# Cross-attention and mixture of experts: the bias and the gate weight of an expert tile change engines, and the pad lookup moves into the expert stage

## The edit

The bias is no longer multiplied by the weight on ScalarE ahead of the matmuls' result (`gate_bias`). VectorE adds the bias to the result (`copy_y`), and ScalarE scales the sum one step later in its stream (`scale_y`). GpSimd issues the add of a tile two steps later in its stream. Two router steps of the last batch stand one tile later. The pad marks lie in `gate` and no longer in `qhat`; they are made at tiles 12 to 14 and looked up after tile 15, not between the last keys and queries. `plan_rest` has four parts at tiles 9 to 12, behind `copy_y`; it had seven at tiles 8 to 14, ahead of it. SyncE writes the padding rows ahead of three tiles, not four.

```diff
-        START += [("K", "", 1), ("L", "", 3)] + tiles(6) + [("K", "", 2)] + tiles(7) + [("K", "", 3)]
-        for m in range(8, M_ALL):
-            START += tiles(m)
+        START += [("K", "", 1)] + tiles(6) + [("L", "", 3)] + tiles(7) + [("K", "", 2)] + tiles(8) + [("K", "", 3)]
+        for m in range(9, M_ALL):
+            START += tiles(m) + ([("C", "", 0)] if m == M0 - 2 else [])
...
-                pool.wait_ge(MOE["y_copied"], mth(m))
+                pool.wait_ge(y_scaled, m + 1)
...
-                    if i == M0:
+                    if i == M0 + 2:
                         pool.wait_ge(planned, 2)
-                    add_rows(i)
+                    if i >= 2:
+                        add_rows(i - 2)
                 elif step == "K":
                     scatter(last, i)
+            add_rows(M_ALL - 2)
+            add_rows(M_ALL - 1)
...
-                        if b is LAST and i == 0:
-                            act.wait_ge(pads_found, 1)
                         act.wait_ge(SEMS["q"], nth("q", b, i))
...
-            def gate_bias(m):
-                e = act.value_load(tile_expert[0:1, m:m + 1], min_val=0, max_val=E - 1)
...
-                act.wait_ge(paid, m + 1)
-                if m >= YS:
-                    act.wait_ge(added[m % YS], 16 * (m // YS + 1))
-                nc.scalar.activation(y_sb[m % YS], be_all[:, bass.ds(e, 1), :].rearrange("p a d -> p (a d)"), ACT.Identity,
-                                     scale=w_sel[:, m % (2 * YS):m % (2 * YS) + 1]).then_inc(bias_gated, 1)
+            def scale_y(m):
+                act.wait_ge(MOE["y_copied"], mth(m))
+                nc.scalar.activation(y_sb[m % YS], y_sb[m % YS], ACT.Identity, scale=w_sel[:, m % (2 * YS):m % (2 * YS) + 1]).then_inc(y_scaled, 1)
...
                 elif step == "M":
-                    gate_bias(i)
+                    if i >= 1:
+                        scale_y(i - 1)
...
-                    elif step == "KV" and b == B - 1 and i in (4, 5, 6):
-                        next(marking, None)
...
-            find_pads(kvb[1])
             queries(B - 1, plan_full(khat[:, 0, :]))
 
             def copy_y(m):
 
                 dve.wait_ge(MOE["m_done"], mth(m))
-                dve.wait_ge(bias_gated, m + 1)
-                nc.vector.scalar_tensor_tensor(y_sb[m % YS], pj[m % 2][:, :], w_sel[:, m % (2 * YS):m % (2 * YS) + 1], y_sb[m % YS],
-                                               ALU.mult, ALU.add).then_inc(MOE["y_copied"], 1)
...
+                if m >= YS:
+                    dve.wait_ge(added[m % YS], 16 * (m // YS + 1))
+                nc.vector.tensor_tensor(y_sb[m % YS], pj[m % 2][:, :], be_all[:, bass.ds(chosen[m], 1), :].rearrange("p a d -> p (a d)"), ALU.add).then_inc(MOE["y_copied"], 1)
...
                 elif step == "M":
-                    if i >= 8:
+                    copy_y(i)
+                    if 9 <= i < 13:
                         next(planning, None)
-                    copy_y(i)
+                    if 12 <= i < 15:
+                        next(marking, None)
...
+                elif step == "C":
+                    find_pads(pj[2])
...
-            pads_of(kvb[1])
             queries(B - 1)
...
+                elif step == "C":
+                    pe.wait_ge(pads_marked, 2)
+                    pe.wait_ge(SEMS["ranked"], nth("ranked", LAST, 2))
+                    for t in range(2):
+                        for e in range(E):
+                            last = nc.tensor.matmul(pj[2][:, t * E + e:t * E + e + 1], marks[:, t, e, :], token_b[:, t:t + 1],
+                                                    start=True, stop=True, skip_group_check=True)
+                    last.then_inc(pads_found, 1)
```

More of the change, by code:

```diff
@@ L186, in xattn_moe_kernel @@
         kvb = [stack.enter_context(nc.psum_tensor(f"kvb{i}", [P, D], F32)) for i in range(2)]
-        marks = qhat[:, :, :].rearrange("p t d -> p (t d)").bitcast(BF16)[:, 0:2 * E * P].rearrange("p (t e c) -> p t e c", t=2, e=E)
+        marks = gate[:, :, :].rearrange("p t d -> p (t d)").bitcast(BF16)[:, 0:2 * E * P].rearrange("p (t e c) -> p t e c", t=2, e=E)
         late_z = [a[:, :].rearrange("p (k c) -> p k c", k=KT) for a in kvb]
@@ L197, in xattn_moe_kernel @@
         scattered = [sem(f"scattered{i}") for i in range(TT)]
-        act_passed = sem("act_passed")
         padded, ends_known, spared = sem("padded"), sem("ends_known"), sem("spared")
@@ L201, in xattn_moe_kernel @@
         added = [sem(f"added{i}") for i in range(YS)]
-        paid, bias_gated = sem("paid"), sem("bias_gated")
+        paid, y_scaled = sem("paid"), sem("y_scaled")
         kept, pads_marked, pads_found = sem("kept"), sem("pads_marked"), sem("pads_found")
@@ L399, in _ @@
             load_halves(7)
-            for m in range(XS + 5, M0 - 4):
+            for m in range(XS + 5, M0 - 3):
                 load_tile(m)
             sp.wait_ge(ends_known, 1)
-            for m in range(M0 - 4, M0):
-                for e in range(2 * (m - M0 + 4), 2 * (m - M0 + 4) + 2):
+            for m in range(M0 - 3, M0):
+                for e in range(3 * (m - M0 + 3), min(3 * (m - M0 + 4), E)):
                     row = sp.value_load(pad_row[0:1, e:e + 1], min_val=0, max_val=E * ROWS - P)
@@ L774, in _ @@
                 elif step == "M":
-                    gate_bias(i)
+                    if i >= 1:
+                        scale_y(i - 1)
                 elif step == "L":
                     exp_gap(LAST, i)
+            scale_y(M_ALL - 1)
         @block.vector
@@ L1052, in plan_rest @@
                 link(nc.vector.tensor_scalar(last_t[:, :], last_t[:, :], 1.0, float(M1), ALU.mult, ALU.subtract))
-                yield
                 link(nc.vector.tensor_scalar(iota_r[:, :], iota_t[:, :], last_t[:, 0:1], None, ALU.add))
@@ L1057, in plan_rest @@
                 link(nc.vector.tensor_tensor(shift_e[:, :], shift_e[:, :], nt[:, 0:E], ALU.subtract))
+                yield
                 link(nc.vector.tensor_scalar(bound, used[:, 1:1 + E], float(P), float(P - 1), ALU.mult, ALU.add))
@@ L1099, in mark_pads @@
                 tokens = token[:, :].rearrange("p (t e) -> p t e", e=1).broadcast_to((P, 2, E))
-                others = tile_b[:, 0:E]
-                link(nc.vector.tensor_scalar(others, early_run[:, :], -1.0, float(2 * P), ALU.mult, ALU.add))
-                link(nc.vector.tensor_tensor(member_place[:, :, :], early[:, :, :], over(others, 2), ALU.add))
+                link(nc.vector.tensor_scalar(early_run[:, :], early_run[:, :], -1.0, float(2 * P), ALU.mult, ALU.add))
+                link(nc.vector.tensor_tensor(member_place[:, :, :], early[:, :, :], over(early_run[:, :], 2), ALU.add))
                 link(nc.vector.tensor_tensor(early[:, :, :], tokens, early[:, :, :], ALU.subtract))
@@ L1106, in mark_pads @@
                 link(nc.vector.tensor_tensor(list_place[:, :, :], list_place[:, :, :], member_place[:, :, :], ALU.add))
+                dve.wait_ge(x2_stored, 16 * B + 16)
                 yield
@@ L1126, in _ @@
             dve.wait_ge(consts, N_CONSTS)
-            marking = mark_pads()
             keys(0, None)
@@ L1138, in copy_y @@
                 dve.wait_ge(MOE["m_done"], mth(m))
-                dve.wait_ge(bias_gated, m + 1)
-                nc.vector.scalar_tensor_tensor(y_sb[m % YS], pj[m % 2][:, :], w_sel[:, m % (2 * YS):m % (2 * YS) + 1], y_sb[m % YS],
-                                               ALU.mult, ALU.add).then_inc(MOE["y_copied"], 1)
-            planning = plan_rest(bias[:, :])
+                if m < 3:
+                    dve.wait_ge(be_loaded, dve.value_load(bias_due[0:1, m:m + 1], min_val=0, max_val=16 * TT) + 16)
+                    passed()
+                if m == 3:
+                    dve.wait_ge(be_loaded, 16 * (1 + TT))
+                if m >= YS:
+                    dve.wait_ge(added[m % YS], 16 * (m // YS + 1))
+                nc.vector.tensor_tensor(y_sb[m % YS], pj[m % 2][:, :], be_all[:, bass.ds(chosen[m], 1), :].rearrange("p a d -> p (a d)"), ALU.add).then_inc(MOE["y_copied"], 1)
+            planning, marking = plan_rest(bias[:, :]), mark_pads()
             for step, kind, i in START:
@@ L1250, in keys @@
                         last.then_inc(SEMS["kv"], 1)
[L1252 to L1258, removed]
             def turn_m(m):
```

## The computation

```python
# x (4, 512, 512), ctx (4, 1024, 512); 16 heads of 32; 8 experts, top 2
q, k = fmap(layernorm(x) @ Wq.T), fmap(ctx @ Wk.T)      # fmap(u) = u + 1 if u > 0 else exp(u)
attn = (q @ (k.T @ v)) / (q @ k.sum(rows) + 1e-6)       # per head
x = x + (attn * sigmoid(layernorm(x) @ Wg.T + bg)) @ Wo.T
z = layernorm(x)
w, sel = top_k(z @ Wr, 2); w = softmax(w)
for e in range(8):
    x = x + gate[..., e:e+1] * (z @ We[e] + be[e])
```

## The kernel as it stood

| | before |
|---|---|
| median of 3 runs | 573.33 us (572.88 to 577.64) |
| the profiled execution | 573.33 us, span 571.8 us |
| granted TensorE clock, mean | 0.977 |
| PE busy | 524.0 us (92%) |
| DVE busy | 312.1 us (55%) |
| ACT busy | 209.1 us (37%) |
| POOL busy | 202.9 us (35%) |
| DMA | 95.58 MB, mean 167 GB/s |
| chain that ended last | PE 61%, DMA 24%, issue 5%, DVE 3% |

### One profiled run, no edit

One profiled execution on the slowest core, in us unless ns is written; L12 is line 12 of the kernel. 1 busy time (PEld: TensorE's weight loads), 2 busy tenths in 40 slices (PEclk: granted clock), 3 DMA queues, 4 the chain that ended last, 5 costly groups with the idle time before them and its releaser, 6 DMA issues.

```text
span 571.8 us, 12311 instructions
## 1 busy us (share of the span) xinstructions
PE 524.0 (92%) x4096; PEld 424.7 (74%) x4096; DVE 312.1 (55%) x947; ACT 209.1 (37%) x372; POOL 202.9 (35%) x229
## 2 busy tenths in 40 slices
PE   6889999999999999999999999899988799978970
PEld 4667788887777888787888878688766677866850
DVE  4384248557435746733673666577675684524530
ACT  5455432434532243353224335222432233313320
POOL 8341543403543040363314134001235533434442
PEclk9999999999999999999999999899998899999995
DMA  8922355433345062345307114774997989757774
GB/s 259 406 95 77 145 174 194 161 134 111 118 180 189 1 221 76 114 155 190 138 0 257 53 68 172 295 271 184 348 361 196 278 183 186 147 119 134 147 93 56
DMA packets 35226, 95.58 MB, mean 167 GB/s; under 512 B 3792, under 2 KB 3792, under 8 KB 34144
## 3 DMA queue, kind: packets, MB, share of 16 engines
q0 software_dynamic: 14672, 43.03, 28.8%
q1 hardware_dynamic: 19200, 49.39, 24.5%
q10 hardware_dynamic: 1296, 2.40, 1.1%
HBM read 53.81 MB, written 40.99 MB: 166 GB/s over the span
## 4 chain that ended last, share of the span: by engine, by line
PE 61%; DMA 24%; issue 5%; DVE 3%; POOLq 2%; POOL 2%; SPq 1%; another core or an unknown queue 1%; ACT 0%; DVEq 0%; ACTq 0%
PE pj L1189 17%; PE pj L1191 17%; PE pj L1190 17%; DMA out_dram<-khat,out_idx 9%; DMA out_dram<-buf,out_idx 6%; PE tp L1181 5%; DMA R<-we_halves 5%; DMA wraw<-in_x_dram 3%; PE pj L1284 3%; PE kvb L1248 2%; POOL out_dram L605 1%; DMA wraw<-in_L_xattn_Wkv_dram 1%; POOLq L599 1%; PE pj L1198 1%; POOLq L600 1%
## 5 line engine op out<-in xcount | busy, mean ns | idle before, releaser
L1189 PE MATMUL pj<-R 128*128 128x512 f32 x448 | 184.9, 413 | 5.8 <-DVE R L811 5.1
L1191 PE MATMUL pj<-R 128*128 128x512 f32 x448 | 176.6, 394 | 0.0
L1190 PE MATMUL pj<-R 128*128 128x512 f32 x448 | 175.9, 393 | 0.0
L1189 PEld LDWEIGHTS pj<-R 128*128 128x128 f32 x448 | 84.9, 189 | 22.8 <-DVE R L811 6.2
L1191 PEld LDWEIGHTS pj<-R 128*128 128x128 f32 x448 | 84.8, 189 | 19.1
L1190 PEld LDWEIGHTS pj<-R 128*128 128x128 f32 x448 | 85.3, 190 | 15.2
L1189 PE MATMUL pj<-R,aux 128*128 x156 | 66.8, 428 | 13.5 <-DVE aux L815 8.6
L1191 PE MATMUL pj<-R,aux 128*128 x156 | 63.3, 406 | 0.0
L1190 PE MATMUL pj<-R,aux 128*128 x156 | 62.4, 400 | 0.0
L880 DVE SCALAR_TENSOR_TENSOR khat<-buf,khat 128x512 f32<-128x512 f32 x32 | 24.7, 773 | 55.5 <-ACT buf L678 55.5
L811 DVE TENSOR_TENSOR R<-tp,R 128x512 fp32r<-128x512 f32 x64 | 43.8, 684 | 19.8 <-ACT R L639 19.7
(11 more groups left out here) (222 smaller groups left out, 708.8 us busy)
## 6 DMA issues: line engine op xcount, KB each, us to landing
we_halves<-aux POOLq DMA_DIRECT2D x14, 1024.0 KB, 4.9
R<-we_halves SPq DMA_DIRECT2D x7, 2048.0 KB
buf<-xs SPq DMA_DIRECT2D x34, 264.0 KB
buf<-in_ctx_dram SPq DMA_DIRECT2D x15, 512.0 KB, 4.0
wraw<-in_L_ffn_We_dram POOLq DMA_DIRECT2D x14, 512.0 KB, 6.5
wraw<-in_x_dram SPq DMA_DIRECT2D x4, 1024.0 KB, 8.7
out_dram<-gate SPq DMA_DIRECT2D x4, 1024.0 KB, 5.7
xs<-zeros SPq DMA_DIRECT2D x8, 264.0 KB
```

What stands on the lines that cost most here:

```text
L1189: nc.tensor.matmul(bank[:, :], s_hi(k), m_hi(k), start=(k == 0), stop=False)
L1190: nc.tensor.matmul(bank[:, :], s_hi(k), m_lo(k), start=False, stop=False)
L1191: last = nc.tensor.matmul(bank[:, :], s_lo(k), m_hi(k), start=False, stop=(k == KT - 1))
```

## Timing with the edit

The edit cost 0.68% of the run time.

The changed kernel takes 577.33 us (median of 20 runs, 572.20 to 582.17) against 573.29 us for the kernel before (median of 20 runs, 568.48 to 577.64). The ratio is 1.0068, with a 95% interval of 1.0041 to 1.0096: slower, by 4.0 us. The profiled execution took 576.85 us, its span is 575.4 us.

A forecast was written before the change was run, and what follows sets the result against it. TensorE, 92% busy, was taken to bound the kernel up to the last batch's queries, then the expert tiles' scatter-adds. 573.3 - 4.0 + 2 = 571.3 us, predicted as 571, range 564 to 579.

The forecast's parts named there:

- the likeliest case: Whole kernel: a time within 1% of the kernel before, given a chance of 0.60.
- I put 2 us on the chain: Expert stage's chain of adds: later first add, later adds 6 and 7 and a last ScalarE pass, partly overlapping, cost 2 us.
- should arrive: Between last batch's keys and queries: 4.0 us taken off TensorE's path, ahead of the ending chain, shows at the end.
- hold back adds 6 and 7 by 2 us: GpSimd's expert stage: third and fourth scatters of rows, ranked one tile later, may start these adds about 2 us later.
- a later first add by 2 us: Start of the adds: the first waits for two router copies and the next tile's copy on ScalarE, estimated 2 us.
- a ring of buffers about as long as before: Expert tiles' result buffers: ScalarE's 26.9 us wait on landed adds becomes VectorE's; two engines either way, length about unchanged.
- one more pass of under 1 us for the last tile: End of the expert stage: the last tile pays one more ScalarE pass, under 1 us.
- the forecast's strongest way to the other side: Expert stage: late ScalarE pass holds up each of 39 adds by 0.3 us, making 583 us; slower by over 1%: 0.13.
- where VectorE has room: Expert tiles 12 to 15: the moved marks and pad matmuls come back there, with VectorE said to have room.

## Looking back

### Why the prediction was wrong

Forecast were 571 us, 4.0 us of gain at the last queries less 2 us of loss on the chain of adds. Measured are 577.3 against 573.3 us: the change goes the other way, though the time lies inside the range of 564 to 579 us and the ratio of 1.0068 inside the likeliest case, within 1%. That the time lies in the range is luck: both terms of the sum failed. The cost was 4.6 to 6.0 us and not 2, the gain 0.7 us at the end and not 4.0.

The main cause of the slower time is this: the way of a tile's result to the output was made later in two places, by the order of GpSimd's stream (the add of a tile stands two steps later) and by bias and weight applied behind the matmuls (VectorE adds the bias, ScalarE scales the sum). With both put back, and the pads and the planning left moved, the kernel took 0.9987 of before (0.9958 to 1.0016). With neither, 1.0068 (1.0041 to 1.0096). Both together, with the planning as before, made 575.25 us out of 569.25 on one chip, 6.0 us.

**The step that failed most is the price of the expert stage, "I put 2 us on the chain".** The two edits cost 6.0 us on that chip and 0.81% by the ratios (1.0068 less 0.9987), 4.6 us. From the first expert tile's matmuls to the last add the traces have 159.55 us before, 162.48 us with only the pads and the planning moved, and 166.80 us in the changed kernel.

**The second step that failed is that the gain ahead of the expert stage "should arrive".** It was to be 4.0 us from the pad marks, the pad matmuls and the slow clock behind them. Up to the first expert tile it was sized well: the tile starts 40.64 us behind the last keys' matmuls and not 44.09, 3.45 us, with 0.66 us of idle time in place of 1.97, no pad matmuls, and a granted clock of TensorE of 1.00 where it was 0.50 for 3.41 us. At the end, with only the pads and the planning moved, 0.13% of the kernel's time, 0.7 us, is left of it (at most 0.42%, 2.4 us). A delay of 7.1 us put in at the same place made the kernel before 7.3 us slower, give or take 2.9; so the place counts, but taking the work from there and putting it into the expert stage is not the same as taking it away.

How the two prices share the loss is known less well. The order costs 0.36% (1.0023 with bias and weight put back, less 0.9987) or 0.46% (1.0068 less 1.0022 with the adds put back; 0.25% by the medians of all runs). Bias and weight behind the matmuls cost 0.57% (1.0044 with adds and router steps as before, less 0.9987) or 0.45% (1.0068 less 1.0023). None of these single differences is known to better than some 0.4%, and the changed kernel itself measured 1.0118 (1.0071 to 1.0164) on another chip; the two together are clear of it.

The order: forecast was that the third and fourth scatters, ranked a tile later, might hold back adds 6 and 7 by 2 us. What the two steps of lag do was overlooked: they put add 2 (the adds are counted from 0) behind the first scatter, and that scatter waits for the ranks that VectorE makes behind its copy of tile 3. GpSimd idles 4.65 us there, with the result of tile 2 ready for the last 3.7 us of them. Add 2 follows add 1 by 7.9 to 10.8 us in the five traces with late adds and by 4.2 to 4.9 us, the landing of add 1, in the six without. Add 3, which waits for add 2 to land, follows by 10.0 to 12.3 us with late adds and by 7.7 to 8.4 us in five of the six without (11.1 us in the other). Add 8 comes 53.9 to 56.0 us from the first tile with late adds, 47.8 to 49.8 us in five of the six without, 54.1 us in that same one. The delay is not carried whole to the end: with the late adds and bias and weight put back, add 8 is 5.4 us later from the first tile than before, the last add 2.1 us. Beside the trace with only the pads and the planning moved it is 4.4 us later at add 8 and 0.9 us earlier at the last add, with a median 1.6 us higher, so what the order costs is read from the medians and not from these two traces.

The Trainium skill, page "Perfetto Trace Analysis", section "Tensor Engine Instruction (MATMUL, LD_WEIGHTS)", says that ScalarE, VectorE and GpSimd are strictly first in, first out. The trace agrees: the scaled result of tile 2 was there at 414.5 us (ScalarE's pass began at 413.8 and took 0.72), and its add went out at 420.86, behind both parts of the scatter that had waited until 418.27.

The scaling: forecast was a later first add by 2 us, a ring of buffers about as long as before, and one more pass of under 1 us for the last tile. Add 0 is 0.95 us later from the first tile (7.20 us in all five traces with the scaling behind the copy, 6.23 to 6.26 in all five with the bias gated ahead), and add 1 2.1 to 2.9 us later (13.9 to 14.3 against 11.4 to 11.7). With the scaling left out they come at 5.5 and 11.7 us. So the mechanism was seen, but taken as a cost at the two ends; the forecast's strongest way to the other side, a late pass in front of every add at 0.3 us each, had it as a cost of each tile, with 583 us far too large. That bias and weight behind the matmuls cost some 0.5% is measured, to the 0.4% above; which part of it does is not settled. Leaving out ScalarE's pass gave 2.7 us back of 6.3 us over before, with intervals that overlap. The rest may lie in VectorE, which now waits itself for a buffer's landed add: without the pass the kernel measured 1.0074 (from 1.0040), with bias and weight on their old engines, where ScalarE has that wait, 1.0023 (up to 1.0047), on two chips.

What stays open is where the 3.4 us go when only the pads and the planning are moved. The planning's four large parts aren't it, since seven parts gave the same 0.9987. The marks and their lookup at tiles 12 to 15 are left, and were not tried by themselves: a version without them has padding rows that repeat a destination within one add. The traces point there. Tiles 9 to 16 start 28.5 us apart in both traces with the pads at their old place and 30.5 to 38.1 us apart in the nine with the pads moved. With the pads alone moved TensorE idles 6.1 of 30.5 us there, and 3.3 of 28.5 us before; 1.82 us of it is a wait for VectorE, which had just written eight marks in 1.38 us. So "where VectorE has room" was not free, but what it costs at the end no run here shows.

### What to carry to other kernels

Where an engine's stream carries two kinds of work, ask of each step what it may now have to stand behind, and follow the wait of that one to its source: here the add of tile 2 came to wait for VectorE's ranks of other rows. If transfers wait for each other's landing, such a delay is passed on, but need not last: with the late adds alone beside the moved pads, 5.4 us at the ninth add were 2.1 us at the last. Read a stage's length in each trace's own time, for the last keys start at 355.8 to 359.1 us in these executions; and since two kernels with the same ratio differed by 4.5 us in that length, a stretch of one trace that gets shorter is no gain until the median follows. Work taken off a critical stretch has to be priced where it is put: here 3.45 us gained in one stage were 0.7 us at the end.

### What the runs showed of the hardware

- Adds into DRAM issued from GpSimd took 1.55 to 1.69 us of that engine each, plain scatters 0.96 to 1.04 us. An add that waited for the one before it to land followed by 4.2 to 4.9 us (adds 1 and 2, no late adds). Adds 2 and 3 were further apart, 7.7 to 8.4 us, and 10.0 to 12.3 us in the traces with late adds and in one without. The share of the 16 DMA engines does not tell these apart: between adds 2 and 3 it was 1.07 in the kernel before (7.7 us) and 0.94 in the changed kernel (10.4 us).
- TensorE's granted clock was 0.50, half of full (matmul starts 0.43 us apart, not 0.23), behind idle times of 3.98 and 3.38 us in the expert stage of the changed kernel: two tiles there took 4.85 us each from first to last matmul start, against 2.6. Behind an idle time of 1.48 us at 443.68 us the starts stayed 0.23 us apart. The chain of waits has the first:

```profile
447.11 3.98 issue
451.09 0.79 PE pj L1182
451.88 0.43 PE pj L1183
```

- From the last keys to the first expert tile the executions repeat within 0.1 us (40.63 to 40.68 us in the nine traces of kernels with the pads moved), from there to the last add two kernels with the same ratio of 0.9987 differ by 4.5 us (162.5 and 157.9 us), and the last keys start at 355.8 to 359.1 us. The spread of the runs, some 10 us in 575, comes in ahead of the keys and in the expert stage, not between them.
